# Two kinds of blocks of adjacency rows, in turn: all transposed on TensorE, or all on VectorE

### What is the reference?

```python
h = jnp.einsum('bnf,fo->bno', input, W)
f1 = h @ a1
f2 = h @ a2
e = f1 + jnp.swapaxes(f2, 1, 2)
e = jnp.where(e >= 0, e, ALPHA * e)
attention = jax.nn.softmax(adj * e, axis=1)
h_prime = jnp.einsum('bij,bjo->bio', attention, h) + bias[None, :, :]
return h_prime + input
```

### What does the change do?

The first half of a batch's columns (blocks 0 to 7, kind A) and the second half (blocks 8 to 15, kind B) are handled in turn. Of an A block TensorE transposes all sixteen tiles; of a B block VectorE transposes all 2048 rows, in two instructions, and TensorE none. A block is now 128 adjacent columns (A), or four runs of 32 adjacent columns (B), so that neither transpose reads with a stride between elements. A loads are of 256 columns and 2 MB, in pieces of 1 KB; B loads are of 512 columns and 4 MB, in pieces of 512 bytes, two quadrants of partitions each on the queues of SyncE and of ScalarE. There are two buffers of each kind. x, bias and output follow the new order of rows, in pieces of 512 bytes. Three PSUM banks serve the four chunks of an A block in rotation. f1 goes to DRAM as rows, after one more TensorE transpose, and the folding of the dots on GpSimd has one more step.

```diff
+    PER_CHUNK = CHUNK // P
     TOTAL = B * BLOCKS
-    ALL_UNITS = B * UNITS
-    PE_TILES = 10
-    PE_ROWS = PE_TILES * P
-    PER_CHUNK = CHUNK // P
-    PE_CHUNKS = -(-PE_TILES // PER_CHUNK)
-    SQ_ROWS = N - PE_ROWS
-    SQUARES = SQ_ROWS // SQ
-    SQ_LOADS = QUADS * SQUARES // SQ_LOAD
-    PARTS = PE_CHUNKS + 1
+    A_BLOCKS = BLOCKS // 2
+    B_BLOCKS = BLOCKS - A_BLOCKS
+    A_COLUMNS = A_BLOCKS * P
+    A_CHUNKS = A_COLUMNS // CHUNK
+    B_CHUNKS = CHUNKS - A_CHUNKS
+    A_PER_UNIT = 2
+    A_WIDTH = A_PER_UNIT * P
+    B_PER_UNIT = PER_CHUNK
+    A_UNITS = A_BLOCKS // A_PER_UNIT
+    B_UNITS = B_BLOCKS // B_PER_UNIT
+    ALL_A_UNITS = B * A_UNITS
+    ALL_B_UNITS = B * B_UNITS
+    A_PARTS = CHUNKS
+    B_PARTS = 2
+    HALF = N // B_PARTS
+    X_LOADS = 1 + B_CHUNKS * QUADS
...
+    def slots_of(b):
+        a, other = list(range(A_BLOCKS)), list(range(A_BLOCKS, BLOCKS))
+        turns = [slot for pair in zip(a, other) for slot in pair]
+        if b == 0:
+            turns = [a[0]] + [slot for pair in zip(a[1:], other) for slot in pair] + [other[-1]]
+        return turns
+    ORDER = [(b, slot) for b in range(B) for slot in slots_of(b)]
+    IS_A = [slot < A_BLOCKS for b, slot in ORDER]
+    BEFORE = [sum(1 for k in range(j) if IS_A[k] == IS_A[j]) for j in range(TOTAL)]
+    PARTS = [A_PARTS if is_a else B_PARTS for is_a in IS_A]
+    PARTS_BEFORE = [sum(PARTS[:k]) for k in range(TOTAL + 1)]
+    A_AT = [k for k in range(TOTAL) if IS_A[k]]
...
-    DOT_STEPS = [2, 3, 4, 5, 6, 7, 8, 9]
-    SUM_STEPS = [6, 10]
-    ADD_STEPS = [10, 11, 12, 13]
-    FOLDED = F // 4
-    adj_by_tile = adj.rearrange("b (t p) (s c) -> b s p t c", p=P, c=CHUNK)
-    adj_by_square = adj.rearrange("b (c r) (s q j) -> b s q r c j", r=SQ, q=QUADS, j=P)
...
+    DOT_STEPS = [3, 4, 5, 6, 7, 8, 9, 10]
+    SUM_STEPS = [7, 11]
+    ROWS_STEP = 8
+    STORE_F1_STEP = 9
+    SPREAD_F1_STEP = 11
+    STORE_OUT_STEP = 8
+    ADD_STEPS = [12, 13, 14, 15]
+    FOLDED = F // 8
+    FOLDS = 3
+    adj_a_cols = adj[:, :, 0:A_COLUMNS].rearrange("b (t p) (u c) -> b u p t c", p=P, c=A_WIDTH)
+    adj_b_cols = adj[:, :, A_COLUMNS:].rearrange("b (c r) (u q j) -> b u q r c j", r=SQ, q=QUADS, j=P)
...
+        def load_quadrants(eng, u, quads):
+            slot = u % B_BUFS
+            wait(eng, sq_made, B_PARTS * B_PER_UNIT * (u - B_BUFS + 1))
+            for q in quads:
+                eng.dma_start(adj_b[quad(q), slot], adj_b_cols[u // B_UNITS, u % B_UNITS, q]
+                              ).then_inc(b_landed[slot], 16)
...
-            def load_unit(u):
-                b, s, slot = u // UNITS, u % UNITS, u % UNIT_BUFS
-                consumed = PER_UNIT * (u - UNIT_BUFS + 1)
-                wait(sp, at_made, PE_CHUNKS * consumed)
-                sp.dma_start(adj_pe[:, slot], adj_by_tile[b, s, :, 0:PE_TILES]).then_inc(pe_landed[slot], 16)
-                wait(sp, sq_made, consumed)
-                for c in range(0, SQUARES, SQ_LOAD):
-                    for q in (0, 2, 1, 3):
-                        some = slice(PE_ROWS // SQ + c, PE_ROWS // SQ + c + SQ_LOAD)
-                        sp.dma_start(adj_sq[quad(q), slot, c:c + SQ_LOAD], adj_by_square[b, s, q, :, some]
-                                     ).then_inc(sq_landed[slot], 16)
...
+            def load_a(u):
+                slot = u % A_BUFS
+                wait(sp, at_made, A_PARTS * A_PER_UNIT * (u - A_BUFS + 1))
+                sp.dma_start(adj_a[:, slot], adj_a_cols[u // A_UNITS, u % A_UNITS]).then_inc(a_landed[slot], 16)
...
-            load_x(0)
-            for u in range(ALL_UNITS):
-                b, s = u // UNITS, u % UNITS
-                if s == 2 and b >= 1 and b + 1 < B:
-                    load_x(b + 1)
-                if s == 1 and b >= 1:
-                    spread_f1(b)
-                load_unit(u)
-                if u == 1:
-                    load_x(1)
-                if u == 2:
-                    sp.dma_start(by_unit(bias_sb[:]), bias_rows).then_inc(bias_landed, 16)
-                if s == 0 and b >= 2:
-                    store_out(b - 2)
-            store_out(B - 2)
+            load_x_a(0)
+            load_a(0)
+            load_quadrants(sp, 0, (0, 1))
+            load_a(1)
+            load_quadrants(sp, 1, (0, 1))
+            load_x_a(1)
+            load_x_b(sp, 1)
+            sp.dma_start(bias_sb[:, 0:A_BLOCKS, :], a_rows(bias)).then_inc(bias_landed, 16)
+            for c in range(A_CHUNKS, CHUNKS):
+                for q in range(QUADS):
+                    sp.dma_start(bias_sb[quad(q), rows_of(c), :], b_rows(bias, c, q)).then_inc(bias_landed, 16)
+            for k in range(TOTAL):
+                b, n = k // BLOCKS, k % BLOCKS
+                if n == 0 and 0 < b < B - 1:
+                    load_x_a(b + 1)
+                    load_x_b(sp, b + 1)
+                if n == STORE_OUT_STEP and b > 0:
+                    store_out(b - 1)
+                if IS_A[k] and BEFORE[k] % A_PER_UNIT == A_PER_UNIT - 1:
+                    u = BEFORE[k] // A_PER_UNIT + A_BUFS
+                    if u < ALL_A_UNITS:
+                        load_a(u)
+                if not IS_A[k] and BEFORE[k] % B_PER_UNIT == B_PER_UNIT - 1:
+                    u = BEFORE[k] // B_PER_UNIT + B_BUFS
+                    if u < ALL_B_UNITS:
+                        load_quadrants(sp, u, (0, 1))
...
+            def store_f1(b):
+                act.wait_ge(rows_made, b)
+                act.copy(f_rows[:], side_ps[0:BLOCKS, 0:P]).then_inc(rows_copied, 1)
+                act.wait_ge(rows_copied, b)
+                act.dma_start(f1_dram[0:A_COLUMNS].rearrange("(r p) -> r p", p=P), f_rows[0:A_BLOCKS, :]
+                              ).then_inc(f1_stored, 16)
+                for c in range(A_CHUNKS, CHUNKS):
+                    act.dma_start(f1_dram[cols(c)].rearrange("(q m a) -> m q a", q=QUADS, a=SQ),
+                                  f_rows[rows_of(c), :].rearrange("m (q a) -> m q a", a=SQ)).then_inc(f1_stored, 16)
+            def spread_f1(b):
+                act.wait_ge(f1_stored, 16 * (1 + B_CHUNKS) * b)
+                wait(act, leaky_done, BLOCKS * (b - 1))
+                act.dma_start(f1_all[:, b % 2, :].rearrange("p (o i) -> p o i", o=1),
+                              f1_dram.rearrange("(o i) -> o i", o=1).partition_broadcast(P)).then_inc(f1_spread, 16)
+            load_x_b(act, 0)
...
+                act.copy(by_slot(f1_all[:, 0, cols(c)], c), of_slots(yT_ps[:, c, :], c)).then_inc(first_drained, 1)
+            load_quadrants(act, 0, (2, 3))
             act.wait_ge(first_drained, CHUNKS)
-            act.wait_ge(first_f2, BLOCKS)
+            act.wait_ge(first_f2, 2)
             leaky(0)
             leaky(1)
+            act.wait_ge(first_f2, BLOCKS)
+            load_quadrants(act, 1, (2, 3))
...
+                if not IS_A[k] and BEFORE[k] % B_PER_UNIT == B_PER_UNIT - 1:
+                    u = BEFORE[k] // B_PER_UNIT + B_BUFS
+                    if u < ALL_B_UNITS:
+                        load_quadrants(act, u, (2, 3))
+                if n == STORE_F1_STEP and b + 1 < B:
+                    store_f1(b + 1)
+                if n == SPREAD_F1_STEP and b + 1 < B:
+                    spread_f1(b + 1)
...
             def multiply(k, part):
-                if part < PE_CHUNKS:
-                    dve.wait_ge(at_made, PE_CHUNKS * k + part + 1)
-                    where = slice(part * CHUNK, min((part + 1) * CHUNK, PE_ROWS))
-                    at = at_ps[:, part, 0:where.stop - where.start]
+                if IS_A[k]:
+                    t = A_PARTS * BEFORE[k] + part
+                    dve.wait_ge(at_made, t + 1)
+                    at, where = at_ps[:, t % AT_BANKS, :], cols(part)
                 else:
-                    dve.wait_ge(sq_made, k + 1)
-                    at, where = sq_t[:], slice(PE_ROWS, N)
+                    dve.wait_ge(sq_made, B_PARTS * BEFORE[k] + part + 1)
+                    at, where = sq_t[:, part], slice(part * HALF, (part + 1) * HALF)
                 rows = block[:, k % BLOCK_BUFS, where]
                 dve.tensor_tensor_reduce(rows, at, rows, 1.0, NEG_BIG, ALU.mult, ALU.max,
                                          part_max[:, k % 4, part:part + 1]).then_inc(s_done, 1)
             def transpose_squares(k):
-                u, m = k // PER_UNIT, k % PER_UNIT
-                slot = u % UNIT_BUFS
+                u, m = BEFORE[k] // B_PER_UNIT, BEFORE[k] % B_PER_UNIT
+                slot = u % B_BUFS
                 if m == 0:
-                    dve.wait_ge(sq_landed[slot], 16 * SQ_LOADS * (u // UNIT_BUFS + 1))
-                square = adj_sq[:, slot].rearrange("p c (a m) -> p m c a", m=PER_UNIT)
-                dve.transpose(sq_t[:].rearrange("p (c a) -> p c a", a=SQ), square[:, m]).then_inc(sq_made, 1)
+                    dve.wait_ge(b_landed[slot], 16 * QUADS * (u // B_BUFS + 1))
+                for part in range(B_PARTS):
```

(134 more changed lines are left out.)

80 lines of the change are left out of this document (32 added, 48 removed).

### What did one profiled run look like?

How to read it: one execution, slowest core, us unless ns; L and a number is a source line. 1 busy time by engine, 2 the same in 40 slices (tenths; PEclk the granted TensorE clock), 3 DMA queues, 4 the chain that set the end, 5 groups by cost and what they waited for, 6 DMA issues and landing times.

```text
span 658.1 us, 8913 instructions
## 1 busy us (share of the span) xinstructions
PE 631.8 (96%) x2581; PEld 382.4 (58%) x2581; DVE 604.5 (92%) x1520; ACT 530.0 (81%) x422; POOL 301.2 (46%) x334
## 2 busy tenths in 40 slices
PE   4399999999999999999999999999999999999998
PEld 3355555665566555665556655666556665556554
DVE  4699999999999999899999999999999999988982
ACT  4588989679996799878997699967899679987871
POOL 0067634655265551755436653465426555120340
PEclk9589999999999999999999999999999999999999
DMA  8999979998698995998969886999859999871101
GB/s 270 295 304 293 288 267 310 284 295 282 175 314 233 297 289 179 265 281 211 309 236 288 252 261 180 283 269 267 283 147 289 268 307 302 260 230 41 64 1 64
DMA packets 166273, 160.13 MB, mean 243 GB/s; under 512 B 17232, under 2 KB 115664, under 8 KB 165328
## 3 DMA queue, kind: packets, MB, share of 16 engines
q1 hardware_dynamic: 166224, 159.56, 82.2%
HBM read 151.06 MB, written 8.45 MB: 242 GB/s over the span
## 4 chain that ended last, share of the span: by engine, by line
PE 88%; DVE 8%; SPq 3%; issue 1%; DMA 0%; DVEq 0%
PE yT_ps L422 63%; PE at_ps L413 21%; DVE block L338 4%; PE side_ps L428 3%; SPq L178 2%; DVE sq_t L347 2%; DVE out_sb L365 1%; DVE f_new L359 1%; PE at_ps L428 0%; DMA adj_sq<-in_adj_dram 0%; DVE part_max L338 0%; DVE z_inv L352 0%; SPq L172 0%; SPq L185 0%; SPq L204 0%
## 5 line engine op out<-in xcount | busy, mean ns | idle before, releaser
L422 PE MATMUL yT_ps<-block,xn 128*128 128x512 f32 x1024 | 503.7, 595 | 0.0
L313 ACT ACTIVATE block<-block,neg_max 128x2048 f32<-128x2048 f32 x128 | 256.6, 2005 | 105.3 <-DVE neg_max L389 105.1
L413 PEld LDWEIGHTS at_ps<-ident,adj_pe 128*128 128x128 f32 x1280 | 211.1, 202 | 178.9 <-issue 154.5
L286 ACT ACTIVATE block<-f_all,f_new 128x2048 f32<-128x2048 f32 x128 | 254.8, 1991 | 1.0 <-DVE f_new L372 1.0
L264 POOL TENSOR_TENSOR xn<-x_in,z_inv 128x128 f32<-128x128 f32 x128 | 106.0, 828 | 306.3 <-DVE z_inv L352 299.0
L338 DVE CUSTOM_DVE_ANT_0 block<-at_ps,block 128x512 f32<-128x512 f32 (+1 forms) x384 | 213.7, 599 | 21.9 <-PE at_ps L413 20.7
L413 PE MATMUL at_ps<-ident,adj_pe 128*128 128x128 f32 x1280 | 214.6, 284 | 12.7 <-DVE part_max L338 10.5
L347 DVE STREAM_TRANSPOSE sq_t<-adj_sq 128x768 f32<-128x768 f32 x128 | 210.3, 1643 | 6.5 <-DMA adj_sq<-in_adj_dram 6.5
L422 PEld LDWEIGHTS yT_ps<-block,xn 128*128 128x128 f32 x1024 | 169.8, 195 | 66.1 <-issue 63.6
L338 DVE CUSTOM_DVE_ANT_0 block<-sq_t,block 128x768 f32<-128x768 f32 x128 | 145.5, 1137 | 0.0
L242 POOL TENSOR_TENSOR products<-x_in,wa_rows 128x512 f32<-128x512 f32 x56 | 72.5, 1294 | 5.9 <-DMA x_in<-in_x_dram 5.9
(11 more groups left out here) (23 smaller groups left out, 44.3 us busy)
## 6 DMA issues: line engine op xcount, KB each, us to landing
adj_pe<-in_adj_dram SPq DMA_DIRECT2D x32, 2560.0 KB, 11.4
adj_sq<-in_adj_dram SPq DMA_DIRECT2D x768, 64.0 KB, 5.1
x_in<-in_x_dram SPq DMA_DIRECT2D x8, 1024.0 KB, 5.5
f_all<-f_dram SPq DMA_DIRECT2D x7, 1024.0 KB, 4.9
out_dram<-out_sb SPq DMA_DIRECT2D x7, 1024.0 KB, 5.6
bias_sb<-in_L_gnn_bias_dram SPq DMA_DIRECT2D x1, 1024.0 KB, 5.6
out_dram<-out_sb SPq DMA_DIRECT2D x4, 256.0 KB, 2.1
f_dram<-f_new SPq DMA_DIRECT2D x7, 8.0 KB, 5.4
```

The source lines that it names most:

```text
L286: act.activation(block[:, k % BLOCK_BUFS, :], f1_all[:, b % 2, :], ACT.Prelu, bias=f_new[:, b % 2, 1, n:n + 1], scale=1.0, alpha=SLOPE).th ...
L313: act.activation(E, E, ACT.Exp, bias=neg_max[:, k % 4:k % 4 + 1], scale=1.0, accum_out=z_sum[:, k % 4:k % 4 + 1]).then_inc(exp_done, 1)
L413: last = pe.transpose(at_ps[:, c, r * P:(r + 1) * P], tile[:, m], ident[:])
L422: pe.matmul(yT_ps[:, c, :], xn[:, k % (LAG + 1), :], block[:, k % BLOCK_BUFS, cols(c)], start=(n == 0), stop=(n == BLOCKS - 1)).then_inc(m ...
```

### What were the times without the change?

| | |
|---|---|
| median of 3 runs | 659.27 us (659.16 to 659.65) |
| profiled execution | 659.89 us, span 658.1 us |
| TensorE busy | 631.8 us (96% of the span) |
| VectorE busy | 604.5 us (92%) |
| ScalarE busy | 530.0 us (81%) |
| GpSimd busy | 301.2 us (46%) |
| 16 DMA engines, hardware queue | 159.56 MB, packets' share of the span 82.2% |
| chain that ended last | TensorE 88%, VectorE 8%, SyncE's queue 3% |

### What was predicted before the run?

The prediction took TensorE to set the pace, busy 96% of the span, VectorE close behind. From 659 us it took 30 for fewer transposes and added 7 for start-up and load waits: 636 us, range 620 to 662.

### Faster or slower?

Change in run time: +26.1%.

The changed kernel takes 832.41 us (829.69 to 833.12, 4 runs) where the kernel before takes 659.46 us beside it (659.16 to 660.09): a ratio of 1.261, 95% interval 1.258 to 1.265. It is 173 us slower; 636 us had been forecast.

The account below looks back on a forecast made before the run.

Parts of the forecast that it names:

- Two transposes fewer per block are worth about 30 us: TensorE: two of ten transposes off the average block, 256 in all, about 30 us less, leaving about 602 us busy.
- VectorE's transpose of adjacent elements takes half the time: VectorE: a pair of blocks' transposes takes 2.19 us instead of 4.38; VectorE falls by 70 us to about 535.
- The engines otherwise keep up: VectorE and ScalarE keep TensorE's new pace near 4.6 us a block; little ScalarE slack, some bubbles, no separate term.
- 7 us for start-up and waits on loads: Kernel start and load waits: 7 us added to the sum.
- The buffers take over 40 us to fill: Start: filling two buffers of both kinds, 12 MB, takes over 40 us; first B load waits behind ScalarE's start-up.
- The loads pass on average: Loads of adj, half at 512 bytes, half at 1 KB, should meet the needed 254 GB/s: 160 MB over 630 us.
- the prediction's second rival: Loads not past 240 GB/s would make about 670 us; no chance of its own, slower in all had 0.19.
- If slower, then by VectorE's transpose: Strongest rival: transpose stays at 2.1 ns per element, VectorE holds 675 us, kernel about 690; slower in all had 0.19.

Follow-up runs that it names:

- a lag of two and the rest mended: Changed kernel with residual one turn earlier, B loads all from SyncE, copies ahead of the exponential: 767.13 us; also without three quarters of B's bytes: 702.22 us.
- the run with the fewest waits left: Changed kernel with lag of three turns, residual one turn earlier, all B loads from SyncE, three quarters of B's bytes left out from the third unit: 663.61 us.

### Why was the prediction wrong?

**The main cause.** The change tied TensorE and VectorE together turn by turn. Before, all transposes of block k were made in turn k - 1, ahead of VectorE's need. Now an A block's fourth chunk has no PSUM bank until VectorE has used the first, so it is transposed inside turn k, behind half of the product of block k - 2. VectorE's turn k thus waits for TensorE's turn k, which waits for ScalarE's exponential of block k - 2 and, between batches, for ScalarE's copies of the finished result out of PSUM; and TensorE's side product (the finished batch's result times W) finds its PSUM bank free only after an addition in VectorE's turn k + 1. No engine can run behind or ahead, so each wait becomes a wait of all. With the products three turns behind instead of two, and nothing else of the schedule changed, the kernel fell from 832.4 to 766.8 us, and TensorE's wait for those copies from 70.3 to 8.0; the kernel before, with the same lag and its copies as late, waited 1.9 us for them in all. With the side product's bank alone freed one turn earlier it took 772.0 us (one run); with the deeper lag, this bank freed earlier and all loads issued by SyncE, 705.7 us. These three edits, which remove no work and no byte, give back 127 of the 173 us. That slack was missing is shown by the run with the deeper lag; that it was the fourth chunk that took it is read from the code and the timeline, since no run moved that chunk alone or gave it a bank.

**The sum of what was lost.** Along this order of edits: 127 us of waiting between engines, ScalarE's for its own issues among it (832.4 - 705.7); 42 us of loads (705.7 to 663.6 us with three quarters of the B loads' bytes gone); and 4 us that remain over the kernel before. Those 4 are a start that is 28.6 us later (135.7 against 107.1) less the engines' gain of 3.6 us in each of 7 batches, 25 us. The shares depend on the order: with the schedule of the changed kernel, leaving out the same bytes gave only 41 us, and with a lag of two and the rest mended 65; with those bytes gone, the third turn of lag was worth 39 us (702.2 to 663.6). Part of the 42 us may even come from the mending: with all loads on SyncE's queue, stretches full of B loads moved 205 GB/s, with two queues between 222 and 286. The deeper lag and the earlier bank with the loads left on two queues were not run.

**Point by point.**

- *Two transposes fewer per block are worth about 30 us.* Right, as far as it can be seen once all else was out of the way: with the deeper lag, the earlier bank, one queue and fewer bytes the batch went from 78.2 to 74.6 us, 3.6 x 8 = 29 us. TensorE was busy for 597.3 us in that run, near the forecast 602.
- *VectorE's transpose of adjacent elements takes half the time, VectorE falls to about 535 us.* Right in kind: 1.19 ns per element where it was 2.14, and 535.2 us busy. That the total is met to the microsecond is luck: the transposes fell by 59 us (210.3 to 151.1) where 70 were counted, and the multiplies, which were counted as unchanged, by 29 (365.5 to 336.1); instructions of VectorE overlap, so the rows don't add up to the total.
- *The engines otherwise keep up; 7 us for start-up and waits on loads.* This is the step that failed: the engines' waits on each other stood in the sum at nothing, in one term of 7 us for start-up and loads, where all waits came to about 202 (173 lost and 29 gained), 127 of them undone by edits of order alone. The sum compared busy times per pair of blocks, and a sum of busy times says nothing of the order in which an engine may begin. The diff showed it: the fourth chunk's entry in the list for turn k, where all entries had been for turn k + 1.
- *The buffers take over 40 us to fill, and the first B load waits for its second half; both are in the 7 us.* Right in kind, wrong in size and place: the first exponential came at 42.0 us instead of 25.5, and the first batch ended 32 us late. With all four quadrants issued by SyncE, and nothing else changed, the first exponential came at 21.8 us and the first batch still ended 32 us late, so that second half costs nothing that counts. The fill does: in the run with the fewest waits left, whose first batch ended 28.6 us late, TensorE waits 19.2 us for its second A load and GpSimd 22.5 us for the next batch's x, which it has to multiply before it scales the current one; both were issued behind a B unit of 4 MB that takes some 21 us. This is read from the waits; no run changed the order of the first loads.
- *The loads pass on average.* Wrong in part. The prediction counted on the 254 GB/s that were needed on average; on one queue B's quadrant loads run at 204 to 211, on two at 222 to 286 together with x and stores. In all, the loads cost about 42 us once the waits between engines were undone, near the 34 us that the prediction's second rival gave for loads below 240 GB/s, but this rival was put as an alternative and not into the sum.
- *If slower, then by VectorE's transpose.* Wrong branch: both rivals named, the transpose and the loads, put the loss into how long one piece of work takes; most of it was one of order.

**What also hid in it.** Waiting costs twice. After idle stretches TensorE's granted clock fell to 0.5, its 1.2 GHz level (mean of the run 0.889, before 0.984), and its busy time rose to 662.7 us for the same instructions that took 597.3 us at a mean clock of 0.972, when it was kept fed: 65 us more. At the boundary between batches, after 6.55 us of waiting, four passes that take 1.88 us elsewhere took 3.75 (clock 0.50 from 338 to 341 us).

**ScalarE as issuer of loads.** Its issues of 1 MB took 5.7 us in the median, up to 10, with other loads ahead of them. The Trainium skill, DMA: Bandwidth & Descriptors, section "Issuing engines are not separate DMA queues", says that issuing from several engines saves only the sequencer's time, usually small beside the transfer itself. Here it wasn't small: it cost ScalarE 53 us of idle time. Issuing all from SyncE was worth 21 us by itself (one run) and nothing once the side product's bank was freed earlier: then GpSimd waited for x and for output stores in the one queue, 57.7 and 48.0 us.

### What carries over to other kernels?

Before adding up busy times, write down for each engine what its turn k needs of the others' turns, before and after. A change that moves one item from "turn ahead" to "same turn, behind something else" takes the slack out of the whole pipeline; its price doesn't show in any duration. When a missing buffer (here a fourth PSUM bank) forces such a move, try a deeper lag first. Long DMA issues stop an engine that computes, and one queue for everything holds up the small loads that others need: look at both before choosing. And write down the order of the first loads: what the second turn needs shouldn't stand behind the fill of a buffer that is needed later.

### What did the runs show of the hardware?

- B's loads, 1 MB into 32 partitions in pieces of 512 bytes, ran at 204 to 211 GB/s at a share of 1.19 to 1.21 in the stretches where they came from one queue and nothing else was in flight. The kernel before moved pieces of the same size, in loads of 64 KB that went round the four quadrants, also on one queue, at 260 GB/s (571 to 575 us of its trace, share 1.23). So the size of the pieces alone isn't it. On two queues the rate went both ways: 203 GB/s (381 to 390 us of the trace after, at first from one queue alone) and 222 (328 to 334), but 286 over 10 us, when SyncE was issuing output stores (from 287.31 us), and 284 over 8 us, when it was issuing x's loads (from 424.25 us). What sets the rate (quadrant, size of a load, its neighbour in the other queue, or place in DRAM) wasn't tried and stays open. The first two rows are of the trace after, the third of the kernel with the deeper lag, the earlier bank and one queue:

```profile
288.00:298.00 10.00, 10.00 (x38) 5.16 (x37) 6.89 (x15) 6.04 (x6) 5.15 (x7) 1.00 1.18 286
430.00:438.00 8.00, 1.71 (x3) 0.80 (x3) 3.53 (x11) 7.05 (x8) 1.71 (x2) 0.82 1.19 284
```

```profile
250.00:268.00 18.00, 15.48 (x61) 8.37 (x61) 15.86 (x38) 14.23 (x13) 14.33 (x19) 1.00 1.20 205
```

- A DMA issue isn't short when others stand ahead of it in the queue: on ScalarE's, 0.32 us for the first 1 MB (at 15.83 us of the trace after), then 7.56, 10.02 and 7.99 us for the next three, and the engine's own instructions stand behind it.
- A multiply of 1024 columns on VectorE took 1.18 us alone (360.70 us in the trace after) and 2.28 us beside GpSimd's products (362.47 us). It was not followed up, and the cause isn't shown.
